# A layer of graph, attention and experts on one core: edge windows read as (src, dst) pairs and prepared in three lumps, token slots on the vector engine

## The chip, the cores and the metric

The kernel runs on one core of a Trainium2 chip. The metric is the time of one execution on the device in microseconds (us). Its engines run side by side, each from its own list of instructions, and wait for each other by semaphores: PE (TensorE, matrix products), DVE (VectorE), ACT (ScalarE), POOL (GpSimd) and SP (SyncE, which only issues DMA transfers here). ACT and POOL issue transfers too. SBUF is the memory on the core with 128 partitions, `ps` is PSUM, into which PE writes.

## The reference, cut to what matters

There are N = 6250 nodes with 256 features and 106250 directed edges (src, dst), sorted by dst. All in float32.

```python
xn = layernorm(x)
agg  = segment_sum(xn[dst_of_edge], src_of_edge, n)       # edge_index = stack([src, dst])
mean = agg / max(segment_sum(1, src_of_edge, n), 1)
gnn  = xn @ W1.T + b1 + mean @ W2.T + b2
q, k, v = xn @ Wq.T, ...                                   # 8 heads of 32
q, k = elu(q) + 1, elu(k) + 1
attn = (q @ (k.T @ v)) / max(q . sum(k), 1e-6)             # linear attention per head
x = x + gnn + attn @ Wproj.T + bproj
xf = layernorm(x);  e = argmax(xf @ router_w.T + router_b) # 32 experts, one per token
x = x + relu(relu(xf @ w1[e] + b1[e]) @ w2[e] + b2[e])
```

## The kernel before, in words

The nodes lie on 125 partitions in 50 slabs (NB, NS); slab s holds node 50 p + s on partition p. The kernel has four stages.

*Starts of the windows.* The edges are cut into NG = 49 windows, one for each 128 values of dst. Since dst is sorted, a window is a contiguous piece of the edge list, and 128 x 18 edges from its start (GE) hold it. DVE counts, for each window, the rows of 10 edges that lie below it: it takes every tenth dst of `dst_rows`, compares it with the window numbers into `below` (128 x 4116), and sums it into `row_n` (L1083 to L1090). PE adds over the partitions (L802), and DVE makes 49 starts of it (L1093, L1094). Ahead of this DVE waits for r_pad and q_c, that is for all of POOL's constants (L442 to L463).

*Slabs and routing.* This stage is a software pipeline. `run_mixed` gets stages with a lag each and runs, in step t, stage work(t - lag) of each, in the order of the list; the first `peel` steps are written out, the middle ones are a loop over two steps, the rest is written out again. All engines run the same steps and wait for each other's semaphores. A slab's work (lags AHEAD and up): DVE statistics (L1189, L1197), POOL the root (L482, L485), ACT the normalised slab (L680), PE its transpose (L828), ACT and DVE its high and low part (L686 xt_h, L1203 xt_l), PE the projections (L835), ACT and DVE keys, queries, and y (kv_act, L692 to L718; L1210; L1216), SP the store of y (L411, store_y). The buffer `yt` has two halves, and ACT's copy into it in kv_act of slab s waits for the store of slab s - 2. A window's work (lags LATE and up): one-hot block numbers, a scan and a rank for each edge, a one-hot of the rank (DVE L1141, L1149, L1158, L1164, L1170, L1180), and PE products which put the edges into their places (L809, L810, L818). With LATE = 4 window g is begun in step g + 4. 

What a window needs first is its edges. SP reads each start into a register and issues two DMAs, one of src and one of dst (L399 to L401), for all 49 windows; then the load of slabs 6 to 49 of x (L403, EARLY = 6; the statistics of slab 6 in step 7 wait for it); then the router's weights (L404, L405); then the stores of y. DVE turns the loaded edges into block numbers and values in ten operations (`prepare`, L1102 to L1112), for windows 0 to 9 at the end of step 2 and for windows 10 to 48 at the end of step 4. The queries qf_all share memory with these buffers: ACT waits for r_prep before it writes slabs 0 and 3.

*Attention and sums over edges.* DVE and PE first do the attention's second half. Then for each of 25 pairs of slabs (`block_sums`), PE builds the counts of all 49 windows from one-hot tiles that DVE makes (L1297, L1298, L915) and multiplies them with y (L925, L926). Between the one-hot tiles DVE handles the pair before: means, statistics, router choice (`choose`), pages of experts (`pages`, last operation gap_e L1394) and, at tile 19, `place` (slot_u L1400). Between pages and place POOL computes each token's slot in five operations (`slots`, L612 to L619), and after place it sends the pair's tokens to their slots in memory with two indirect DMAs (L628).

*Experts.* Tokens come back sorted by expert, 128 at a time, and pass through the two layers; POOL writes them out (L651).

## Time and profile before

| | |
|---|---|
| median of 3 runs | 1432.75 us (1432.21 to 1435.57) |
| the profiled execution | 1432.3 us, its span 1430.5 us |
| PE busy | 1261.1 us, 88% |
| DVE busy | 1111.7 us, 78% |
| ACT, POOL busy | 654.7 us and 374.5 us |
| granted TensorE clock, mean | 0.957 |

The span runs from the first to the last instruction of the profile; the time of the execution lies 1.8 us above it. The page of the profile begins so:

```profile
PE 1261.1 (88%) x9659; PEld 1136.6 (79%) x9659; DVE 1111.7 (78%) x4133; ACT 654.7 (46%) x1503; POOL 374.5 (26%) x581
PE   0106999999997999999999999999999999994995
DVE  3126999999998976888887788888788888764773
PEclk9758999999998999999999999999999999996998
DMA  3145111111118393000000000000000000042651
```

The first line gives each engine's busy time, share of the span and instructions. The others cut the span into 40 equal slices of 35.8 us: a digit is the busy share of the slice in tenths, for PEclk the granted TensorE clock, for DMA the mean share of the 16 DMA engines.

### The profile page before, as it was taken

To read this page: it belongs to the slowest core of one execution; us is meant where nothing else is said; L and a number is where in the kernel's file an instruction comes from. 1 tells how busy PE (TensorE), PEld (TensorE's weight loads), DVE (VectorE), ACT (ScalarE), POOL (GpSimd) and SP (SyncE) were. 2 spreads that over 40 slices of the span, in tenths; PEclk is the share of its full clock that TensorE was granted. 3 is DMA by queue.
4 is the path that set the end of the run, shared out by engine and by line. 5 is a ranking of instruction groups with operands and counts; after the bars stand their busy time and mean duration, and the time that the engine had idled before them with its cause. 6 is when DMAs were issued, how large, how long until landed. Compare 5 with 4: busy or idle time off the path is not lost.

```text
span 1430.5 us, 33958 instructions
## 1 busy us (share of the span) xinstructions
PE 1261.1 (88%) x9659; PEld 1136.6 (79%) x9659; DVE 1111.7 (78%) x4133; ACT 654.7 (46%) x1503; POOL 374.5 (26%) x581
## 2 busy tenths in 40 slices
PE   0106999999997999999999999999999999994995
PEld 0105888888886688999999999999999999983773
DVE  3126999999998976888887788888788888764773
ACT  1103566655651244444444444444444444442772
POOL 4002333333332000211221121221121122113776
PEclk9758999999998999999999999999999999996998
DMA  3145111111118393000000000000000000042651
GB/s 94 12 75 115 43 37 41 39 39 43 38 44 236 89 252 95 9 7 8 7 15 7 7 7 8 7 10 12 7 7 7 8 7 15 7 126 83 197 175 40
DMA packets 66748, 74.29 MB, mean 52 GB/s; under 512 B 22680, under 2 KB 50182, under 8 KB 66517
## 3 DMA queue, kind: packets, MB, share of 16 engines
q1 hardware_dynamic: 49270, 46.78, 13.1%
q0 software_dynamic: 16624, 25.78, 6.1%
q10 hardware_dynamic: 816, 1.31, 0.3%
q8 instruction: 14, 0.23, 0.1%
q14 instruction: 24, 0.20, 0.0%
HBM read 37.43 MB, written 40.44 MB: 54 GB/s over the span
## 4 chain that ended last, share of the span: by engine, by line
PE 68%; DVE 10%; issue 6%; DMA 4%; POOL 1%; DVEq 1%; ACT 0%; POOLq 0%; ACTq 0%; SPq 0%
PE ps L925 20%; PE ps L926 19%; PE ps L915 9%; PE ps L835 6%; PE ps L818 6%; DMA tokens_in<-nobody 3%; PE ps L1055 2%; DVE ohr L1180 2%; PE ps L1064 2%; DVE vals L1158 2%; PE ps L1045 1%; DVE x_sb L1327 1%; DVE den L1260 1%; PE ps L860 1%; DVE x_sb L1284 1%
## 5 line engine op out<-in xcount | busy, mean ns | idle before, releaser
L925 PE MATMUL ps<-yy,cnt_T 128*126 128x258 f32 x2450 | 662.1, 303 | 7.2 <-DVE x_sb L1327 5.7
L926 PE MATMUL ps<-yy,cnt_T 128*126 128x256 f32 x2450 | 610.4, 281 | 0.0
L745 ACT CAST cnt_T<-ps 128x512 fp32r<-128x512 f32 x625 | 358.9, 578 | 407.4 <-PE ps L915 404.6
L925 PEld LDWEIGHTS ps<-yy,cnt_T 128*126 128x126 f32 x2450 | 460.1, 188 | 16.1 <-DVE x_sb L1327 9.5
L926 PEld LDWEIGHTS ps<-yy,cnt_T 128*126 128x126 f32 x2450 | 459.7, 188 | 0.0
L1298 DVE TENSOR_SCALAR ohs<-iota_b,cols 128x256 bf16<-128x256 bf16 x1225 | 354.2, 289 | 0.0
L1297 DVE TENSOR_SCALAR oht<-iota_b,cols 128x128 bf16<-128x128 bf16 x1225 | 309.6, 253 | 10.5 <-PE ps L915 4.7
L915 PE MATMUL ps<-ohs,oht 128*128 128x256 bf16 x1225 | 237.6, 277 | 1.2 <-DVE ohs L1298 1.2
L835 PE MATMUL ps<-wkv_h,xt_h 128*125 128x512 f32 x100 | 36.9, 451 | 86.2 <-DVE xt_l L1203 57.8
L597 POOL TENSOR_SCALAR fve<-x_sb 125x1 f32<-125x1 f32 x50 | 13.7, 274 | 325.5 <-DVE x_sb L1347 285.7
L915 PEld LDWEIGHTS ps<-ohs,oht 128*128 128x128 bf16 x1225 | 76.4, 98 | 28.1 <-DVE ohs L1298 1.4
L818 PEld LDWEIGHTS ps<-vals,ohr 128*128 128x128 bf16 x882 | 80.3, 116 | 18.2 <-DVE ohr L1180 13.3
L818 PE MATMUL ps<-vals,ohr 128*128 128x50 bf16 x882 | 89.8, 272 | 3.1 <-DVE ohr L1180 0.3
L651 POOL DMA_INDIRECT out<-ys,xs x80 | 78.9, 986 | 40.3 <-DVE ys L1529 21.7
L1322 DVE TENSOR_SCALAR cm<-ps 125x2 f32<-125x2 f32 x25 | 4.0, 159 | 109.6 <-PE ps L926 109.6
L692 ACT COPY vv<-ps 125x256 f32<-125x256 f32 x50 | 18.7, 374 | 149.2 <-PE ps L835 149.2
L835 PEld LDWEIGHTS ps<-wkv_h,xt_h 128*125 128x125 f32 x100 | 15.5, 195 | 87.1 <-issue 76.4
L628 POOL DMA_INDIRECT tokens_in<-x_sb,slot_u x50 | 62.3, 1246 | 67.3 <-DVE slot_u L1400 34.3
L482 POOL TENSOR_SCALAR ve<-mv 125x2 f32<-125x2 f32 x25 | 10.1, 403 | 214.2 <-DVE mv L1197 214.2
L1180 DVE TENSOR_TENSOR ohr<-rank,iota_r 128x2304 bf16<-128x2304 bf16 x49 | 65.9, 1345 | 0.0
L612 POOL TENSOR_SCALAR over<-fresh 125x64 f32<-125x64 f32 x25 | 10.1, 405 | 196.8 <-DVE gap_e L1394 196.8
L1149 DVE TENSOR_TENSOR_SCAN pre<-restart,ohI 128x450 bf16<-128x450 bf16 x49 | 61.4, 1253 | 0.2 <-DVE ohI L1141 0.2
...
## 6 DMA issues: line engine op xcount, KB each, us to landing
...
yy<-y_table POOLq DMA_DIRECT2D x6, 1792.0 KB, 12.7
...
```

The lines of the kernel that those rows point to most:

```text
L628: gp.indirect_dma_start(tokens_in, bass.IndirectOffsetOnAxis(ap=slot_u[:, s:s + 1], axis=0), x_sb[:, s, :], None).then_inc(sc_out, 16)
L651: gp.indirect_dma_start(out, bass.IndirectOffsetOnAxis(ap=xs[:, k, t, C_ID:C_ID + 1].bitcast(U32), axis=0), ys[:, k, t, :], None, bounds_c ...
L745: act.copy(cnt_T[par][:].rearrange("p t h n -> p (t h n)"), ps[:, BANK[par], 0:(256 if par == 2 else 512)]).then_inc(a_cn, 1)
L818: mm = pe.matmul(ps[:, 7, 0:2 * NI], ohr[par][:, c // 2, :, c % 2], vals[par][:, :, :, c].rearrange("p k i -> p (k i)"), start=(c == 0), s ...
L835: mm = pe.matmul(out, t[:, par, c, :], w[:, c, :], start=(n == 0 and c == 0), stop=(n == 2 and c == 1))
L915: mm = pe.matmul(ps[:, BANK[place_of(q)], t * 256:(t + 1) * 256], oht[:, buf, t, :], ohs[:, buf, t, :], start=True, stop=True)
L925: pe.matmul(ps[0:NB + 1, 2 + h, 0:D + 2], w, yy[:, g, D:YW], start=(first and t == 0), stop=False)
L926: mm = pe.matmul(ps[0:NB + 1, 2 + h, 0:D], w, yy[:, g, 0:D], start=False, stop=(last and g == NG - 1))
L1149: v.tensor_tensor_scan(pre[par], restart, ohI[par], 0.0, ALU.mult, ALU.add).then_inc(r_pre, 1)
L1180: v.tensor_tensor(ohr[par], col, slots, ALU.is_equal).then_inc(r_ohr, 1)
L1297: v.tensor_scalar(oht[:, buf, t, :], iota_b[:, 0:128], cols[:, 0, c:c + 1], None, ALU.is_equal)
L1298: last = v.tensor_scalar(ohs[:, buf, t, :], iota_b[:], cols[:, 1, c:c + 1], None, ALU.is_equal)
```

## The change

The kernel gets one more input, `pairs`, with src and dst of an edge side by side. A window is one DMA from it; window 0 starts at edge 0 and is loaded without its start. The load of slabs 6 to 49 of x goes from SP's queue, where it stood behind the windows, to POOL's, ahead of the constants that need a wait; bias and wp go behind the windows on SP. The starts wait for three constants and not for all, and DVE halves `below` by an addition before it reduces it. LATE is 5, and `prepare` runs three times: windows 0 to 3 at the end of step 4, 4 to 11 at the end of step 7, 12 to 48 at the end of step 14; ACT waits for the last lump ahead of slab 11. Sixteen steps are written out (PEEL). `slots` moves from POOL to DVE, into `place`, in four steps (the first of two instructions).

```diff
 NR2 = NR + 1
-BEGIN = 10
-LATE = 4
+CUTS = (0, 4, 12, NG)
+LATE = 5
+PEEL = 16
 NI = NS // 2
...
-def gps_layer(nc, x, src, dst, wkv, wyz, wq, wproj, bias3, rw, rb, w1, w2, out):
+def gps_layer(nc, x, src, dst, pairs, wkv, wyz, wq, wproj, bias3, rw, rb, w1, w2, out):
...
         row_i = prep.enter_context(nc.sbuf_tensor("row_i", [128, NR], I32))
-        below = prep.enter_context(nc.sbuf_tensor("below", [128, NG * NR2], BF16))
-        src_i, dst_i, nb_i, blk_i = (prep_buffer(n, I32) for n in ("src_i", "dst_i", "nb_i", "blk_i"))
+        below = prep.enter_context(nc.sbuf_tensor("below", [128, NG * NR2], BF16))[:].rearrange("p (w k) -> p w k", w=NG)
+        prep.enter_context(nc.sbuf_tensor("first_queries", [128, 512], F32))
+        ends = prep.enter_context(nc.sbuf_tensor("ends", [128, 2 * EC], I32))[:].rearrange("p (e k) -> p e k", k=2)
+        src_i, dst_i = (ends[:, :, k:k + 1].rearrange("p e a -> p (e a)") for k in range(2))
+        nb_i, blk_i = (prep_buffer(n, I32) for n in ("nb_i", "blk_i"))
         tile_f, half_f = (prep_buffer(n) for n in ("tile_f", "half_f"))
...
             "s_rt", "s_ew", "f_st", "f_ag", "f_mean", "f_rs", "f_xf", "f_tr", "f_xt", "f_lg", "f_lb"))
-        z_out, f_top, f_oe, pe_rank, f_pg, f_up, f_slot, p_eid, p_tok = (sem(n) for n in (
-            "z_out", "f_top", "f_oe", "pe_rank", "f_pg", "f_up", "f_slot", "p_eid", "p_tok"))
+        z_out, f_top, f_oe, pe_rank, f_pg, f_up, f_slot, p_eid, v_tok = (sem(n) for n in (
+            "z_out", "f_top", "f_oe", "pe_rank", "f_pg", "f_up", "f_slot", "p_eid", "v_tok"))
         p_k, p_w, sc_out, f_nx, pe_xs, a_xs, a_wx, pe_hid, v_hid, pe_ys, v_ys = (sem(n) for n in (
...
         r_rows, r_start = sem("r_rows"), sem("r_start")
-        r_win = [sem(f"r_win{k}") for k in range(2)]
+        r_win = [sem(f"r_win{k}") for k in range(3)]
         r_oh, r_pre, pe_rk, r_prod, r_r, r_ohr, v_val, pe_rt, a_rv, r_ready = (sem(n) for n in (
...
         def _(sp):
+            def load_window(w, begin):
+                sp.dma_start(ends[:, w * GC:(w + 1) * GC], pairs[bass.ds(begin, GE), :].rearrange("(p c) k -> p c k", c=GC)
+                             ).then_inc(r_win[sum(w >= c for c in CUTS[1:])], 16)
             sp.dma_start(dst_rows[:], dst[0:128 * ER].rearrange("(p c) -> p c", c=ER)).then_inc(r_ld, 16)
...
                 sp.dma_start(x_sb[a:b, 0:EARLY, 0:D], x_v[a:b, 0:EARLY]).then_inc(s_in0, 16)
+            load_window(0, 0)
+            sp.wait_ge(r_start, 1)
+            for w in range(1, NG):
+                load_window(w, sp.value_load(starts[0:1, w:w + 1], min_val=0, max_val=E - GE))
             sp.dma_start(bias_sb[:], bias3.rearrange("a d -> () a d").to_broadcast([128, 3, D])).then_inc(s_w, 16)
             sp.dma_start(wp_sb[:], wproj.rearrange("(c p) o -> p c o", p=128)).then_inc(s_w, 16)
-            sp.wait_ge(r_start, 1)
-            for w in range(NG):
-                begin = sp.value_load(starts[0:1, w:w + 1], min_val=0, max_val=E - GE)
-                for t, a in ((src_i, src), (dst_i, dst)):
-                    sp.dma_start(t[:, w * GC:(w + 1) * GC], a[bass.ds(begin, GE)].rearrange("(p c) -> p c", c=GC)).then_inc(r_win[int(w >= BEGIN)], 16)
-            for a, b in HALVES:
-                sp.dma_start(x_sb[a:b, EARLY:NS, 0:D], x_v[a:b, EARLY:NS]).then_inc(s_in, 16)
             sp.dma_start(rw_sb[:], rw.rearrange("(c p) o -> p c o", p=128)).then_inc(s_rt, 16)
...
         def _(gp):
-            gp.memset(nobody[:], 0.0).then_inc(r_pad, 1)
             gp.memset(row_w[:], 1000.0).then_inc(r_pad, 1)
+            gp.iota(iota_w[:], [[1, NG], [0, 2]], base=0, channel_multiplier=0, allow_small_or_imprecise_dtypes=True).then_inc(r_pad, 1)
+            gp.memset(ones_f[:], 1.0).then_inc(r_pad, 1)
             gp.memset(ident[:], 0.0).then_inc(q_c, 1)
...
             gp.memset(before[:], 1.0).then_inc(q_c, 1)
-            gp.memset(ones_f[:], 1.0).then_inc(q_c, 1)
             gp.memset(restart[:], 1.0).then_inc(q_c, 1)
             gp.memset(mhalf[:], -0.5).then_inc(q_c, 1)
+            gp.memset(nobody[:], 0.0).then_inc(q_c, 1)
+            for a, b in HALVES:
+                gp.dma_start(x_sb[a:b, EARLY:NS, 0:D], x_v[a:b, EARLY:NS]).then_inc(s_in, 16)
             gp.wait_ge(q_c, 6)
...
             for t, pattern, base, mult in ((iota_b, [[1, 256]], 1, 0), (iota_r, [[1, 128], [0, 2]], 0, 0),
-                                           (iota_i, [[1, NI], [0, GC]], -NI, 0), (iota_w, [[1, NG], [0, 2]], 0, 0),
-                                           (base_f, [[128, NG]], -1, 0)):
+                                           (iota_i, [[1, NI], [0, GC]], -NI, 0), (base_f, [[128, NG]], -1, 0)):
                 gp.iota(t[:], pattern, base=base, channel_multiplier=mult, allow_small_or_imprecise_dtypes=True).then_inc(q_c, 1)
-            gp.wait_ge(r_pad, 2)
-            gp.memset(nobody[:, C_ID:C_ID + 1].bitcast(I32), NOBODY).then_inc(r_pad, 1)
+            gp.memset(nobody[:, C_ID:C_ID + 1].bitcast(I32), NOBODY).then_inc(q_c, 1)
             gp.iota(x_sb[:, :, C_ID:C_ID + 1].bitcast(I32), [[1, NS], [0, 1]], base=0, channel_multiplier=NS).then_inc(q_c, 1)
...
             low_weights()
-            run_mixed(gp, [(AHEAD, NS, of_pair(root1)), (AHEAD + 4, NS, add_root), (AHEAD + 4, NS, add_exponents)], AHEAD + 7)
+            run_mixed(gp, [(AHEAD, NS, of_pair(root1)), (AHEAD + 4, NS, add_root), (AHEAD + 4, NS, add_exponents)], PEEL)
             gp.wait_ge(s_w, 32)
...
-            def slots(g):
-                over_t = [NB, 2, NE]
-                gap_t = gap_e.rearrange("p (a e) -> p a e", a=1).to_broadcast(over_t)
-                open_t = open_e.rearrange("p (a e) -> p a e", a=1).to_broadcast(over_t)
-                gp.wait_ge(f_pg, g * 6 + 6)
-                gp.tensor_scalar(over, fresh, 0.0, None, ALU.is_ge).then_inc(p_tok, 1)
-                gp.tensor_tensor(fresh, fresh, open_t, ALU.add).then_inc(p_tok, 1)
-                gp.wait_ge(p_tok, g * 5 + 2)
-                gp.tensor_tensor(over, over, gap_t, ALU.mult).then_inc(p_tok, 1)
-                gp.wait_ge(p_tok, g * 5 + 3)
-                gp.tensor_tensor(fresh, fresh, over, ALU.add).then_inc(p_tok, 1)
-                gp.wait_ge(p_tok, g * 5 + 4)
-                gp.tensor_tensor(slot_e, fresh, oe, ALU.mult).then_inc(p_tok, 1)
             def send(g):
...
                 if g == G - 1:
-                    gp.wait_ge(p_tok, (g - 1) * 5)
+                    gp.wait_ge(v_tok, (g - 1) * 4)
                     gp.wait_ge(x1_ready, 1)
...
                     expert_ids(g - 1)
-                    slots(g - 1)
                     send(g - 1)
             expert_ids(G - 1)
-            slots(G - 1)
             send(G - 1)
...
                     act.wait_ge(p_wl, 3)
-                if isinstance(s, int) and s == 3:
+                if isinstance(s, int) and s == 11:
                     act.wait_ge(r_prep, 2)
...
             run_mixed(act, [(AHEAD + 1, NS, of_pair(norm)), (LATE + 2, NG, store_slots), (AHEAD + 3, NS, kv_act), (AHEAD + 2, NS, xt_high),
-                            (AHEAD, NS, of_pair(less_mean))], AHEAD + 7)
+                            (AHEAD, NS, of_pair(less_mean))], PEEL)
...
-            pe.wait_ge(q_c, 15)
+            pe.wait_ge(r_pad, 3)
             pe.wait_ge(r_rows, 1)
             pe.matmul(ps[0:1, 4, 0:NG], ones_f[:, 0:1], row_n[:], start=True, stop=True).then_inc(pe_rows, 1)
+            pe.wait_ge(q_c, 15)
...
             run_mixed(pe, [(LATE + 2, NG, route), (AHEAD + 5, NS, context), (AHEAD + 3, NS, kvyz), (AHEAD + 2, NS, tr), (LATE, NG, ranks)],
-                      AHEAD + 7, {LATE + NG + 2: fit})
+                      PEEL)
+            fit()
             pe.wait_ge(r_fit, 1)
...
             v.wait_ge(r_ld, 16)
-            v.wait_ge(r_pad, 2)
-            v.wait_ge(q_c, 15)
+            v.wait_ge(r_pad, 3)
             then(v.tensor_scalar(row_i[:], dst_rows[:].rearrange("p (k r) -> p k r", r=ROW)[:, :, 0:1].rearrange("p k a -> p (k a)"),
...
             over_w = [128, NG, NR2 // 2, 2]
-            then(v.tensor_tensor(below[:].rearrange("p (w k b) -> p w k b", w=NG, b=2),
+            then(v.tensor_tensor(below.rearrange("p w (k b) -> p w k b", b=2),
                                  row_w[:].rearrange("p (a k b) -> p a k b", a=1, b=2).to_broadcast(over_w),
                                  iota_w[:].rearrange("p (w a b) -> p w a b", a=1, b=2).to_broadcast(over_w), ALU.is_lt))
-            then(v.tensor_reduce(row_n[:], below[:].rearrange("p (w k) -> p w k", w=NG), mybir.AxisListType.X, ALU.add))
+            then(v.tensor_tensor(below[:, :, 0:NR2 // 2], below[:, :, 0:NR2 // 2], below[:, :, NR2 // 2:NR2], ALU.add))
+            then(v.tensor_reduce(row_n[:], below[:, :, 0:NR2 // 2], mybir.AxisListType.X, ALU.add))
             v.sem_inc(r_rows, 1)
...
-            def prepare(w0, w1):
+            def prepare(part):
+                w0, w1 = CUTS[part], CUTS[part + 1]
                 a, b = w0 * GC, w1 * GC
-                v.wait_ge(r_win[int(w0 > 0)], 32 * (w1 - w0))
+                v.wait_ge(r_win[part], 16 * (w1 - w0))
                 then(v.tensor_scalar(nb_i[:, a:b], src_i[:, a:b], (NS + 1) / 2, 1.0 / NS, ALU.add, ALU.mult))
...
-                prepare(0, BEGIN)
+                v.wait_ge(q_c, 15)
+                prepare(0)
...
-                prepare(BEGIN, NG)
+                prepare(1)
+            def third_part():
+                prepare(2)
                 v.sem_inc(r_prep, 1)
...
                           (AHEAD + 3, NS, xt_low), (LATE, NG, hot_block), (LATE + 1, NG, sum_rank), (AHEAD + 4, NS, keys), (LATE, NG, count_own), (LATE, NG, values), (LATE + 1, NG, hot_rank), (AHEAD + 4, NS, low)],
-                      AHEAD + 7, {2: first_part, 4: second_part, LATE + NG + 1: checks})
+                      PEEL, {LATE - 1: first_part, LATE + 2: second_part, LATE + 9: third_part})
+            checks()
             fit()
...
                 v.wait_ge(f_top, g * 4 + 4)
-                wait(v, p_tok, g * 5)
+                wait(v, v_tok, g * 4)
                 v.tensor_tensor(oe, of_experts(falling), of_tokens(best), ALU.is_equal).then_inc(f_oe, 1)
...
+            def slots(g):
+                open_t = of_experts(open_e)
+                v.wait_ge(f_pg, g * 6 + 6)
+                for t in range(2):
+                    last = v.scalar_tensor_tensor(over[:, t], fresh[:, t], 0.0, gap_e, ALU.is_ge, ALU.mult)
+                last.then_inc(v_tok, 1)
+                v.tensor_tensor(slot_e, fresh, open_t, ALU.add).then_inc(v_tok, 1)
+                v.wait_ge(v_tok, g * 4 + 2)
+                v.tensor_tensor(over, over, slot_e, ALU.add).then_inc(v_tok, 1)
+                v.wait_ge(v_tok, g * 4 + 3)
+                v.tensor_tensor(slot_e, over, oe, ALU.mult).then_inc(v_tok, 1)
             def place(g):
-                v.wait_ge(p_tok, g * 5 + 5)
+                slots(g)
+                v.wait_ge(v_tok, g * 4 + 4)
                 with nc.allow_low_precision(reason="slots are whole numbers below 2**14"):
...
     lay = {
-        "x": a["x"], "src": a["src"], "dst": a["dst"],
+        "x": a["x"], "src": a["src"], "dst": a["dst"], "pairs": np.stack([a["src"], a["dst"]], 1),
         "wkv": a["L0_mix_Wkv"].T, "wyz": np.concatenate([a["L0_gnn_W2"].T, a["L0_gnn_W1"].T], 1),
```

## Rows read from the trace of the kernel before

**Rows 1.** Table of stretches: stretch, length, busy us per engine (instructions), PEclk, DMA share, GB/s.
```profile
18.00:96.00 78.00, 7.16 (x24) 5.35 (x24) 7.41 (x22) 6.65 (x20) 5.20 (x7) 0.72 0.13 12
96.00:127.00 31.00, 15.29 (x88) 12.78 (x88) 19.63 (x33) 5.02 (x16) 3.36 (x4) 0.72 1.01 191
...
140.00:420.00 280.00, 276.88 (x1935) 236.33 (x1934) 279.66 (x480) 170.51 (x550) 103.19 (x131) 1.00 0.13 40
...
512.00:1284.00 772.00, 764.18 (x6472) 728.59 (x6471) 614.14 (x3120) 368.68 (x646) 143.78 (x280) 1.00 0.10 27
```

**Rows 2.** Timeline of SP's queue: start, duration, engine, line, operation, out<-in.
```profile
19.16 0.36 SPq L401 DMA_DIRECT2D dst_i<-in_dst  x1
20.28 0.33 SPq L401 DMA_DIRECT2D src_i<-in_src  x1
...
94.43 0.38 SPq L401 DMA_DIRECT2D dst_i<-in_dst  x1
94.86 16.95 SPq L403 DMA_DIRECT2D x_sb<-in_x  x2
...
116.49 314.37 SPq L411 DMA_DIRECT2D y_table<-yt  x50
```

**Rows 3.** Timeline of DVE: first and last operation of each prepare, idle in brackets.
```profile
35.26 0.25 DVE L1102 TENSOR_SCALAR nb_i<-src_i 128x180 int32<-128x180 int32 x1 [15.79 <-DMA dst_i<-in_dst]
...
38.17 0.25 DVE L1112 TENSOR_TENSOR blk<-blk,valid 128x180 bf16<-128x180 bf16 x1
...
96.17 0.53 DVE L1102 TENSOR_SCALAR nb_i<-src_i 128x702 int32<-128x702 int32 x1 [53.70 <-DMA dst_i<-in_dst]
...
102.49 0.53 DVE L1112 TENSOR_TENSOR blk<-blk,valid 128x702 bf16<-128x702 bf16 x1
```

**Rows 4.** Waits from 115 to 135 us: us in total, times, longest.
```profile
ACT yt L716 <- DMA y_table<-yt: 11.7, 1, 11.7
...
DVE st L1189 <- DMA x_sb<-in_x: 8.7, 1, 8.7
```

**Rows 5.** Timeline of DVE: xt_l of slabs 3 and 49, one idle, the checks.
```profile
130.14 0.42 DVE L1203 TENSOR_TENSOR xt_l<-ps,xt_h 128x250 fp32r<-128x250 f32 x1
...
136.63 0.63 DVE L1164 SCALAR_TENSOR_TENSOR prod<-ps,ohI 128x450 f32<-128x450 f32 x1 [0.78 <-PE ps L810]
...
424.14 0.41 DVE L1203 TENSOR_TENSOR xt_l<-ps,xt_h 128x250 fp32r<-128x250 f32 x1
...
430.29 1.06 DVE L1125 TENSOR_REDUCE good<-valid 128x1 f32<-128x882 bf16 x1
```

**Rows 6.** Timeline of the start, DVE and POOL.
```profile
6.95 0.87 DVE L1083 TENSOR_SCALAR row_i<-dst_rows 128x83 int32<-128x83 int32 x1 [6.95 <-POOL nobody L463]
...
8.25 2.42 DVE L1087 TENSOR_TENSOR below<-row_w,iota_w 128x4116 bf16<-128x4116 bf16 x1
10.71 4.44 DVE L1090 TENSOR_REDUCE row_n<-below 128x49 f32<-128x4116 bf16 x1
...
15.27 2.34 POOL L503 TENSOR_TENSOR wyz_l<-w_raw,wyz_h 128x1024 fp32r<-128x1024 f32 x1
...
15.95 1.70 DVE L1094 TENSOR_SCALAR starts<-start_f 1x49 int32<-1x49 f32 x1
```

**Rows 7.** DMA issues (out<-in, queue, count, KB, us to landing) and one POOL timeline row.
```profile
dst_rows<-in_dst SPq DMA_DIRECT2D x1, 415.0 KB, 3.9
...
yy<-y_table POOLq DMA_DIRECT2D x6, 1792.0 KB, 12.7
...
460.67 0.93 POOL L520 DMA_DIRECT2D yy<-y_table  x1 [18.70 <-DVE qs L1277]
```

**Rows 8.** Timeline of DVE behind the loop: hot_e of 125x32 twice, and slot_u.
```profile
1288.07 0.41 DVE L1374 SCALAR_TENSOR_TENSOR hot_e<-lgt,top_e,falling 125x32 f32<-125x32 f32 x2
...
1293.55 0.22 DVE L1400 TENSOR_REDUCE slot_u<-slot_e 125x2 uint32<-125x64 f32 x1 [1.96 <-POOL slot_e L619]
```

**Rows 9.** Waits from 520 to 1240 us: us in total, times, longest.
```profile
DVE cm L1322 <- PE ps L926: 97.6, 23, 5.3
```


## The prediction

> **What bounds the kernel now.** I read the table of stretches first [rows 1]. It shows three kinds of stage. From 18 to 96 us the DMA engines are 13% busy, PE has 7.16 us of work in 78 us and DVE 7.41: nobody works. From 96 to 127 us the DMA share is 1.01. From 140 to 420 us DVE is busy 279.66 of 280.00 us and PE 276.88, so both are full there and DVE is the fuller. The long stage from 512 to 1284 us is PE's: 764.18 of 772.00 us, DVE 614.14.
>
> The waits say what ends the two poor stretches. Behind 18 to 96 us stands SP's own queue [rows 2]: it loads the 49 windows one after the other, two DMAs each, and issues the last at 94.43 us. DVE waits 53.70 us for it at 96.17 [rows 3]. Only then does SP issue the large load of x (5.5 MB, slabs 6 to 49), which holds its queue for 16.95 us, and the first store of y stands behind that at 116.49. Two waits end this [rows 4]: DVE for x 8.7 us, and ACT's copy into yt for the store of y of two steps before, 11.7 us, to 128.8. ACT's wait ends last, since DVE needs what ACT does next (xt_l at 130.14 [rows 5]). I call the end of ACT's wait T; it is 128.8 us now. It falls in step 6, whose kv_act is that of slab 2. From there DVE runs step after step with no gap: xt_l of slab 3 at 130.14 and of slab 49 at 424.14, 46 steps, 6.39 us each [rows 5].
>
> **The change, part by part.**
>
> *1. The starts of the windows come earlier.* DVE's first operation now waits until 6.95 for all of POOL's constants [rows 6]; afterwards for three of them and for dst_rows, which lands 3.9 us after 0.82 [rows 7], so at 4.7: 2.2 us gained. The reduction of 4.44 us goes over half as many elements, 2.2, and an addition of half the size of the 2.42 us comparison comes in, 1.2: 1.0 gained. The operation `starts` took 1.70 us for 49 numbers, though the same operation over 128x180 took 0.25 [rows 3]; it ended at 17.65 and POOL's wyz_l, which ran beside it, at 17.61. In the new order POOL's low parts of the weights come later, so I take 0.2 for it: 1.5 gained, with 0 as the other end. The starts are ready at 17.65 - 4.7 = 12.95 (to 14.5), and SP issues as now 1.03 us after, at 14.0. The Trainium skill (SBUF — State Buffer, "Who interferes with whom") says that a VectorE operation in a two-port mode and a GpSimd instruction block each other for the whole instruction; the trace's two ends at 17.6 agree. By it the 1.5 us comes back if POOL is inside any other operation at that moment, and the sum would be 1.5 us more.
>
> *2. One DMA per window.* From the second DMA of a window to the first of the next are 20.28 - 19.16 = 1.12 us, and the pace of both together is (94.43 - 19.16)/48 = 1.57; the second DMA's share is 0.43 to 0.48 [rows 2]. With one DMA I take 1.13. Window 0 needs no start and is issued before. 48 x 1.13 = 54.2: the last issue is over at 68.2. The bounds are 1.05 and the old 1.57.
>
> *3. What stands behind the windows on SP.* The large load of x is gone to POOL. Four small loads are left (bias, wp, rw, rb), two of them moved behind the windows. Each at the 0.37 of a window's issue would be 1.5 us; rw and rb took 116.49 - 111.81 = 4.7 behind the full queue [rows 2]. I take 2.2 for the four: SP comes to the first store of y at 70.4. It lands in 12.3 us now, beside x; the nearest undisturbed transfer is dst_rows with 3.9 [rows 7], so T = 74.3. Range 70 to 80. That is 54.5 us earlier.
>
> *4. Does anything else come later than 74?* On POOL the load of x stands ahead of the constants, the low weights and the roots. POOL's own DMA of 896 rows of 2 KB held it 0.93 us [rows 7], which for these 5500 rows of 1 KB gives 5.7; SP was held 16.95 by the same load. Its transfers of 1792 KB land in 12.7, so 5.5 MB in 39: at about 42 us, well before T, so the 8.7 us wait for x goes and nothing takes its place. The weights share the DMA engines with it. In the worst case they come with the last of x at 43; then 7 us for their high and low parts (the low ones 2.5 x 2.34 [rows 6]), and three steps of 7 us: 71. All of this hides under SP's windows, with 3 us to spare in that case and some 25 in the likely one. first_part (four windows, landed near 20) and the eight windows of second_part (near 29) aren't waited for either. The third lump is used at the end of step 14, T + 50, its last window landed at 70.
>
> *5. What comes back behind T.* Before T now, both prepares were made while DVE had nothing to do. They take 3.16 us for 180 columns and 6.85 for 702 [rows 3], so 1.9 + 7.1 ns a column: 2.4 for 72, 2.9 for 144, 6.6 for 666. The first lump still lies before T. The second (end of step 7) and the third (end of step 14) lie in the stretch in which DVE has no gap: 2.9 + 6.6 = 9.5. src and dst are now read with a stride of two: nb_i, 0.53 us for 702 now, may take the 0.9 at most of a one-element-a-cycle pass, 0.4 more, which I leave to the range. Also routing runs one step later against the slabs (LATE 5, not 4), so at T one window less is done. At the end, the last full step takes 6.39 where the light one took 424.14 to 430.29 with its idle, and then a step with the routing of window 48: I count from the rows about the last slab 4.1 us more. Against it stands an idle 0.78 us of DVE in the first step behind T at 136.63 [rows 5]. Together +12.8; bounds +4 (if DVE's lumps fill idle that I don't see) and +17 (if PE's clock falls in the gap of 6.6 us: it stood at 0.72 in the idle stretches [rows 1]).
>
> *6. Sixteen steps written out, not eight.* The same instructions in the same order; no row shows a written-out step slower than a looped one. 0, at most 1 either way.
>
> *7. Slots on DVE.* Per pair of slabs POOL's five operations go and DVE gets two of 125x32 (hot_e, two such, took 0.41 [rows 8]) and three of 125x64 at about 0.2: 1.05 us. In 512 to 1284 us DVE waits 97.6 us in 23 blocks for PE's sums, 4.2 each [rows 9]; that covers 1.05, and PE, the bound there, sees nothing. Were that cover gone it would cost 25 x 1.05 = 26. Behind the loop it is on the path twice, but only the last counts, as POOL's sends fill the first: slot_u waited 1.96 us for POOL [rows 8], and 1.05 - 0.1 takes its place: -1.0.
>
> **Sum.** -54.5 + 12.8 - 1.0 = -42.7. The profiled execution has a span of 1430.5 and a time of 1432.3, so span 1387.8 and time 1389.6; the median of the runs is 0.45 above that execution: 1390.
>
> **The rivals.**
> *a. The windows keep their pace.* If a window's 1.57 us was not the two issues but the reading of the start and something per window, pairing gains nothing there: 48 x 0.43 = 20.6 us less, 1411. For it: a window costs 1.12 us of which only 0.37 is the issue. Against: the second DMA stands in the row with its own 0.38 and a start 0.43 to 0.48 after the first.
> *b. Less comes back.* DVE's lumps and the extra step cost 4 instead of 12.8, or the starts and stores are quicker: 1380. For it: PE has 1% of idle only, so the two are near each other. Against: DVE's 279.66 of 280.
> *c. POOL is held by the load of x and sets T.* From POOL's release to T are 5 us of constants (all were done at 6.95, some 2 us of them now stand ahead of the load), 6 of low weights (2.5 times the 2.34 of wyz_l [rows 6]), an estimated 3 for the first slab and three steps of 7 (6.39 and the slower clock): 35. So it decides from a release at 39 us on, and each us later is a us lost; at 60, 1411.
> *d. Slower than before, by the same place.* With 42.7 us to lose, the release has to come at 82 us, so POOL held for 79 us; one 20% later, at 98, gives 1449. For it: no row shows POOL with a load of 5500 rows, and 0.93 us per 896 rows may hide work done behind the issue. Against: the same load held SP 16.95, and POOL's transfers land at 141 GB/s. The Trainium skill (SBUF — State Buffer, "SBUF: two separate sides") warns of this place: a DMA issued from GpSimd has its descriptors written by GpSimd, which VectorE's two-port operations lock out. By it the load would be late by DVE's busy time at most, and no run here shows a POOL load beside such operations; that DVE is busy 7.41 us in 18 to 96 us speaks for a small price.
>
> **How the numbers follow.** Forecast 0.72 (1382 to 1398), a 0.08, b 0.06, c 0.09, d 0.03, and 0.02 for something that eats the gain just to nothing. Range 1379 to 1408: it holds the forecast, b nearly whole and half of c. What a measurement of this kernel can tell from no change is about 0.3%, 4 us: faster 0.95, same 0.02, slower 0.03.
>
> **What would show it.** Right: SP's window issues 1.13 us apart and over near 68; ACT's wait at yt for the y store ends at 71 to 78; DVE prepares of about 2.4, 2.9 and 6.6 us, the last about 50 us behind T, PE idle beside it; the step again 6.39; the routing's end (fits) near 390; the main stage as long as now, with DVE waiting about 3 us a block; slot_u with no wait for POOL. Wrong: POOL's low weights ending past 40 us, or kv_act of slab 2 waiting for PE and not for the store; a window pace near 1.57; a step that isn't 6.39; PE waiting for DVE's one-hot tiles in the main stage.

## The result and the profile after

The changed kernel takes 1392.82 us (median of 4 runs, 1391.65 to 1398.33), the kernel before in the same comparison 1433.14 us (1432.21 to 1435.57): ratio 0.9724, 95% interval 0.9695 to 0.9753, so 40 us faster. The profiled execution has a span of 1390.2 us (before 1430.5) at a mean granted clock of 0.96. The forecast was 1390 with a range of 1379 to 1408.

The table of stretches of the kernel after (columns as in [rows 1]):
```profile
14.00:72.00 58.00, 21.41 (x92) 17.09 (x92) 16.21 (x40) 12.58 (x37) 12.31 (x13) 0.75 0.58 99
...
110.00:380.00 270.00, 260.29 (x1805) 222.64 (x1804) 267.48 (x457) 157.71 (x510) 96.01 (x122) 0.98 0.13 39
...
474.00:1245.00 771.00, 764.33 (x6476) 729.32 (x6475) 627.82 (x3239) 368.90 (x647) 108.58 (x165) 1.00 0.10 27
```
Before, 18 to 127 us was the poor part: 78 us with nobody at work, then 31 us of loading x. Now one poor stretch of 58 us is left, the full stretch of the steps begins some 50 us earlier, and in it DVE is still the engine that is nearly always busy (267.48 of 270). PE is now 10 us short of full there; 6.9 of them are one wait behind the third prepare, below. In the main stage POOL has lost 35 us and DVE has gained 14, while PE's busy time is the same (764.18 and 764.33).

SP's queue, the answer to [rows 2]:
```profile
2.31 67.70 SPq L398 DMA_DIRECT2D ends<-in_pairs  x49
...
72.09 0.72 SPq L417 DMA_DIRECT2D y_table<-yt  x2
```
The row with x49 runs from window 0, which needs no start, to the last issue at 70.01. The first y store leaves at 72.09 where it left at 116.49. POOL's timeline and ACT's show the load of x and the end of the wait that I called T:
```profile
2.94 2.90 POOL L458 DMA_DIRECT2D x_sb<-in_x  x2
...
77.69 0.37 ACT L706 CAST yt<-ps 125x256 fp32r<-125x256 f32 x1 [31.51 <-DMA y_table<-yt]
```
T is at 77.69, before at 128.8: 51.1 us earlier. ACT waits for the same thing as before, the store of y of two steps ago; only its cause sits earlier in SP's queue.

DVE's timeline, the answer to [rows 3] and [rows 5]: the first and last operation of the three prepares, then xt_l of slab 49 and the first check:
```profile
29.43 0.20 DVE L1095 TENSOR_SCALAR nb_i<-ends 128x72 int32<-128x72 int32 x1 [5.63 <-DMA ends<-in_pairs]
...
32.59 0.20 DVE L1105 TENSOR_TENSOR blk<-blk,valid 128x72 bf16<-128x72 bf16 x1
...
84.34 0.22 DVE L1095 TENSOR_SCALAR nb_i<-ends 128x144 int32<-128x144 int32 x1
...
87.01 0.23 DVE L1105 TENSOR_TENSOR blk<-blk,valid 128x144 bf16<-128x144 bf16 x1
...
132.28 0.85 DVE L1095 TENSOR_SCALAR nb_i<-ends 128x666 int32<-128x666 int32 x1
133.17 1.26 DVE L1096 SCALAR_TENSOR_TENSOR tile_f<-nb_i,ends 128x666 f32<-128x666 int32 x1
...
139.12 0.51 DVE L1105 TENSOR_TENSOR blk<-blk,valid 128x666 bf16<-128x666 bf16 x1
...
384.12 0.41 DVE L1201 TENSOR_TENSOR xt_l<-ps,xt_h 128x250 fp32r<-128x250 f32 x1
393.50 1.06 DVE L1123 TENSOR_REDUCE good<-valid 128x1 f32<-128x882 bf16 x1
```
The lumps take 3.4, 2.9 and 7.35 us. A step without one is as long as before (6.77 and 5.98 us in turn); the step with the third lump takes 14.36. From xt_l of slab 49 to the check are 9.38 us, before 6.15. The check came at 430.29 and comes at 393.50: 36.8 us of the 51.1 are left there. Behind it 3.5 more are gained, of which 1.0 is the slots (experiment 1); the rest is scatter.

### The profile page after: what moved, and what is told of

Its sections match the earlier page's. It is cut to its first block, busy times and chain, and to the rows that moved or that the text cites. A ratio compares the mean times of both kernels' runs of the same rounds, so it can differ in the third digit from the quotient of the medians.

```text
span 1390.2 us, 33789 instructions
## 1 busy us (share of the span) xinstructions
PE 1265.4 (91%) x9659; PEld 1141.4 (82%) x9659; DVE 1127.9 (81%) x4269; ACT 654.6 (47%) x1503; POOL 342.1 (25%) x458
## 4 chain that ended last, share of the span: by engine, by line
PE 75%; DVE 10%; issue 6%; DVEq 1%; POOL 1%; DMA 0%; ACT 0%; POOLq 0%; ACTq 0%
PE ps L917 22%; PE ps L918 21%; PE ps L907 9%; PE ps L826 6%; PE ps L809 6%; PE ps L1047 3%; PE ps L1056 3%; DVE ohr L1178 2%; DVE vals L1156 2%; PE ps L1037 2%; DVE den L1259 1%; DVE x_sb L1326 1%; PE ps L851 1%; PE ps L927 1%; PE ps L894 1%
## 5 line engine op out<-in xcount | busy, mean ns | idle before, releaser
L1297 DVE TENSOR_SCALAR ohs<-iota_b,cols 128x256 bf16<-128x256 bf16 x1225 | 350.3, 286 | 0.0
L1296 DVE TENSOR_SCALAR oht<-iota_b,cols 128x128 bf16<-128x128 bf16 x1225 | 314.1, 257 | 10.5 <-PE ps L907 4.7
L641 POOL DMA_INDIRECT out<-ys,xs x80 | 78.3, 979 | 40.3 <-issue 20.7
L826 PE MATMUL ps<-wkv_h,xt_h 128*125 128x512 f32 x100 | 37.3, 456 | 42.9 <-ACT xt_h L676 30.9
L498 POOL TENSOR_TENSOR x_sb<-x_sb,z 125x256 f32 (+1 forms) x50 | 38.0, 760 | 97.4 <-ACT z L708 97.4
L504 POOL TENSOR_TENSOR qf_all<-qf_all,qx 125x256 f32 (+1 forms) x50 | 54.8, 1097 | 0.0
L826 PEld LDWEIGHTS ps<-wkv_h,xt_h 128*125 128x125 f32 x100 | 15.7, 198 | 44.1 <-ACT xt_h L676 32.5
## 6 DMA issues: line engine op xcount, KB each, us to landing
x_sb<-in_x POOLq DMA_DIRECT2D x1, 4928.0 KB, 31.9
```

What stands on the lines that cost most here:

```text
L641: gp.indirect_dma_start(out, bass.IndirectOffsetOnAxis(ap=xs[:, k, t, C_ID:C_ID + 1].bitcast(U32), axis=0), ys[:, k, t, :], None, bounds_c ...
L826: mm = pe.matmul(out, t[:, par, c, :], w[:, c, :], start=(n == 0 and c == 0), stop=(n == 2 and c == 1))
L1296: v.tensor_scalar(oht[:, buf, t, :], iota_b[:, 0:128], cols[:, 0, c:c + 1], None, ALU.is_equal)
L1297: last = v.tensor_scalar(ohs[:, buf, t, :], iota_b[:], cols[:, 1, c:c + 1], None, ALU.is_equal)
```

## The experiments

Experiments 1 to 9 change the kernel after, experiment 10 the version of experiment 9. Times are read in two ways: the total, and the points T (end of ACT's wait at yt), check (DVE's first `good`, where routing ends), last `cr` (the end of the main stage) and first `xsn` (the start of the expert stage) of one profiled execution. The points are needed, since what lies behind `xsn`, the expert stage, took from 120.65 to 126.9 us in executions in which its code was the same (section on the hardware).

**1. The slots on POOL again.** The five operations of before are back in POOL's program, the four on DVE go.
```
-                slots(g)                      # DVE, four operations
-                v.wait_ge(v_tok, g * 4 + 4)
+                v.wait_ge(v_tok, g * 5 + 5)   # POOL has slots(g), five operations
```


> The changed kernel with the slots back on POOL in five operations, everything else as changed. Theory (slots on DVE are hidden in the main stage and save about 1 us behind it): the main stage is as long as in the changed kernel, DVE waits for PE's sums about 4.2 us a block and not 3.6, slot_u waits about 2 us for POOL again, and the span is 1 to 1.5 us longer, near 1391.5. Rival (the move costs or gains something in each of the 25 blocks, by DVE's and POOL's operations meeting): the stage differs by 3 us or more, one way or the other.

Measured: 1400.34 us in one run, span 1398.3. DVE's timeline of this kernel, the last `cr` and `slot_u` of the last pair:
```profile
1248.23 0.17 DVE L1340 RECIPROCAL cr<-cm 125x2 f32<-125x2 f32 x1
...
1263.29 0.22 DVE L1416 TENSOR_REDUCE slot_u<-slot_e 125x2 uint32<-125x64 f32 x1 [1.96 <-POOL slot_e L626]
```
and the same two of the kernel after:
```profile
1245.93 0.17 DVE L1323 RECIPROCAL cr<-cm 125x2 f32<-125x2 f32 x1
...
1259.99 0.22 DVE L1413 TENSOR_REDUCE slot_u<-slot_e 125x2 uint32<-125x64 f32 x1
```
15.06 against 14.06 us: the slots' move is worth 1.0 us, as the prediction had it. The bracket shows the wait of 1.96 us that it removes; DVE's own operations (0.29, 0.22, 0.22 and 0.22 us) take its place. From the end of routing (`cx`) to the last `cr` this kernel takes 849.6 us, the kernel after 848.3, and experiments 2 to 10, which all have the slots on DVE, 848.8 to 850.2: the main stage doesn't see where the slots are. Of the 8 us in the span 4.2 lie in the expert stage, so the total can't decide this.

**2. Windows by two loads, as before.** All else of the change stays.
```
-                sp.dma_start(ends[:, w * GC:(w + 1) * GC], pairs[bass.ds(begin, GE), :]...
+                for t, a in ((src_i, src), (dst_i, dst)):
+                    sp.dma_start(t[:, w * GC:(w + 1) * GC], a[bass.ds(begin, GE)]...
```


> The changed kernel with two DMAs per window (src and dst apart, as before). Theory (SP's queue of windows sets T, one issue is 0.43 us): the window loop is 48 x 0.43 = 20.6 us longer, ACT's wait at yt ends at 77.7 + 20.6 = 98, the third prepare is 0.7 us shorter (no stride of two), span near 1410, ratio to the kernel before 0.986. Rival (reading the start paces the loop and the second issue hides): span within 5 us of 1390.

Measured: 1428.26 us, ratio to before 0.9947 (0.9929 to 0.9965). SP's timeline of this kernel:
```profile
35.96 4.65 SPq L399 DMA_DIRECT2D ends<-in_src  x1
...
99.78 0.38 SPq L399 DMA_DIRECT2D ends<-in_dst  x1
...
102.24 0.73 SPq L418 DMA_DIRECT2D y_table<-yt  x2
```
T is at 108.78, 31.1 us later than after, where some 20 were expected. The windows take 85.5 us from 14.25 to the last issue, against 55.4 when paired. With no large load beside them a window costs 1.57 us with two DMAs [rows 2] and 1.10 with one (experiment 3): 0.47 a window or 22 us of the 30 are the second issue, as rival a had to deny. The other 8 are a thing that I had not priced: five issues of 1.56 to 4.65 us instead of 0.36, 11 us too much in all, four of them while POOL's load of x is in flight. The paired version, with half as many DMAs, has two such issues (1.68 and 2.17) and loses some 3 us so. Against the kernel before, T is 20.0 us earlier here, the check 5.9 and the median time 6.6: most of the 20 pays for what comes back behind T, which this version has too.

**3. The load of x on SP behind the windows.** POOL's `dma_start` of x goes, the same two stand on SP between the windows and bias.
```
-                gp.dma_start(x_sb[a:b, EARLY:NS, 0:D], x_v[a:b, EARLY:NS]).then_inc(s_in, 16)
+                sp.dma_start(x_sb[a:b, EARLY:NS, 0:D], x_v[a:b, EARLY:NS]).then_inc(s_in, 16)
```


> The changed kernel with the load of slabs 6 to 49 of x on SP, behind the windows, as before. Theory (POOL's load lies wholly under the windows; on SP it holds the queue 17 us and delays the store of y): the first store is issued near 89, ACT's wait ends near 101, windows land in 1.7 us and first_part starts some 6 us earlier without any use, span 1412 to 1416. Rival (the load beside the windows costs as much as it hides, by slower windows and weights): ACT's wait ends before 90, span under 1400.

Measured: 1424.28 us, ratio 0.9933 (0.9908 to 0.9959). SP's timeline:
```profile
2.31 66.12 SPq L398 DMA_DIRECT2D ends<-in_pairs  x49
68.48 16.76 SPq L409 DMA_DIRECT2D x_sb<-in_x  x2
...
91.62 20.42 SPq L419 DMA_DIRECT2D y_table<-yt  x3
```
T is at 104.96, 27.3 us later and 4 beyond the 101 expected; the profiled execution, the quickest of its runs, has a span of 1418.3, 2.3 beyond the most that I had expected. The load holds SP 16.76 us, as the 16.95 of [rows 2], and it held POOL 2.90: the same bytes, another queue. Behind it the four small loads take 6.3 us instead of 2.1, which I had not counted, and the store lands 13.3 us after its issue. The row with x49 gives the other side: the windows are over 1.6 us sooner, though the first that needs a start is issued 1.4 us later (15.62 against 14.26; the section on the prediction says why). Without the load beside them 48 windows take 52.8 us, with it 55.7: it costs them 2.9 us. The DMA view from 14 to 30 us, first of the kernel after (issues: count, KB each, median us to landing), shows why:
```profile
ends<-in_pairs SPq DMA_DIRECT2D x14, 18.0 KB, 15.8
```
and of this kernel:
```profile
ends<-in_pairs SPq DMA_DIRECT2D x13, 18.0 KB, 1.6
```
A window of 18 KB lands 15.8 us after its issue beside POOL's load, 1.6 without it. That is the wait of 5.63 us of the first prepare above; in this kernel that prepare starts at 22.01 instead of 29.43. It costs nothing as long as it lies in a stretch that waits for T anyway; in experiment 9 it doesn't.

**4. Routing one step behind the slabs less.** Is the longer way from the last slab to the check the price of LATE 5?
```
-LATE = 5
+LATE = 4
-   PEEL, {LATE - 1: first_part, LATE + 2: second_part, LATE + 9: third_part})
+   PEEL, {LATE - 1: first_part, LATE + 3: second_part, LATE + 10: third_part})
```


> The changed kernel with LATE = 4: routing is one step earlier against the slabs; the first lump is prepared at the end of step 3, the other two at the ends of steps 7 and 14 as in the changed kernel. Theory (the later routing leaves one window more behind the store's wait, which shows at the end of the steps): from xt_l of slab 49 to the checks 6.2 us and not 9.4, T unchanged at about 77.7, routing over 3.2 us earlier. Rival (the extra window hides in PE's work at the end): less than 1 us.

Measured: 1394.19 us in one run. The two rows of DVE:
```profile
384.69 0.41 DVE L1201 TENSOR_TENSOR xt_l<-ps,xt_h 128x250 fp32r<-128x250 f32 x1
390.83 1.06 DVE L1123 TENSOR_REDUCE good<-valid 128x1 f32<-128x882 bf16 x1
```
6.14 us, as before; after 9.38. T came 0.7 us later (78.40), and still the check is 2.7 earlier. The term exists and is 3.2 us, not the 4.1 that I had counted.

**5. Prepare in the gap.** 36 windows (648 columns) are prepared before T, where DVE waits, 9 (162 columns) in step 14.
```
-CUTS = (0, 4, 12, NG)          LATE + 2: second_part
+CUTS = (0, 4, 40, NG)          LATE + 1: second_part
```


> The changed kernel with the cuts at windows 4 and 40 and the second prepare at the end of step 6, so that 36 windows are prepared while DVE waits for ACT and the store of y, and 9 windows at the end of step 14. Theory (DVE has no gap in the steps, so a prepare there costs its whole length): 10.3 us of prepares behind the wait become about 3.3, T stays at 77.7, span 7 us shorter, near 1383. Rival (PE and DVE are so even that a prepare is half hidden in PE's side, or the longer wait for windows moves T): span within 3 us of 1390.

Measured: 1394.58 us, ratio 0.9713 (0.9696 to 0.973): no better than the kernel after as a whole. At the check it is 4.7 us ahead (388.79), at the first `xsn` 3.3 (1266.25), and the expert stage then took 6.1 us longer. So the rival's number for the span came (1393.0), but not by its mechanism: of the 7 us 4.7 are there at the check, and they were lost in a stage that the edit doesn't touch. Of the 2.3 that are missing at the check, 1.6 are waits of DVE for PE in the steps behind T (`prod` for ps), 3.6 us here and 2.0 in the kernel after. DVE's big lump in this kernel:
```profile
61.66 0.50 DVE L1095 TENSOR_SCALAR nb_i<-ends 128x648 int32<-128x648 int32 x1 [14.57 <-DMA ends<-in_pairs]
62.20 0.83 DVE L1096 SCALAR_TENSOR_TENSOR tile_f<-nb_i,ends 128x648 f32<-128x648 int32 x1
...
67.63 0.49 DVE L1105 TENSOR_TENSOR blk<-blk,valid 128x648 bf16<-128x648 bf16 x1
```
It takes 6.46 us, and the formula of the prediction, 1.9 + 7.1 ns a column, gives 6.5. The operations that read `ends` with a stride of two are as quick here as those beside them that don't, so the stride costs nothing. In the kernel after nb_i and tile_f took 0.85 and 1.26 us. The difference is POOL, whose timeline there has
```profile
132.04 0.73 POOL L498 TENSOR_TENSOR x_sb<-x_sb,z 125x256 f32<-125x256 f32 x1 [1.77 <-ACT z L708]
132.73 0.99 POOL L504 TENSOR_TENSOR qf_all<-qf_all,qx 125x256 f32<-125x256 f32 x1
```
nb_i, issued at 132.28, ends 0.5 us after about 132.63, and tile_f 0.83 after about 133.6: each ends as if it had begun when an operation of POOL was nearly or quite over. The same two were slow in this kernel's small lump too (0.60 and 0.74 us for 162 columns at 130.47, with POOL's pair beside it, against 0.22 and 0.31 for 144 in the kernel after at 84.34, with POOL idle). And the first lump of 72 columns takes 3.36 us in the kernel after, where POOL's pair runs beside it from 31.10 to 32.50, and 2.41 in experiment 3, where it doesn't. The Trainium skill (SBUF — State Buffer, "Who interferes with whom") says that VectorE and GpSimd share one pair of ports and that, where both want it, the later instruction is blocked until the other is through. The trace agrees: 0.35 and 0.4 us, and none where POOL rests.

**6. The four small loads behind the first two y stores.**
```
+            for s in range(2):
+                store_y(s, s)
             sp.dma_start(bias_sb[:], ...)      # and wp, rw, rb
-            run(sp, NS, [(0, store_y)])
+            run(sp, NS - 2, [(0, lambda s, par: store_y(s + 2, par))])
```


> The changed kernel with the loads of bias, wp, rw and rb issued behind the stores of y of slabs 0 and 1 and not ahead of them. Theory (T = end of the windows + four issues + the landing of the store, which stands behind 0.6 MB of loads): the store is issued 2.0 us earlier and lands in about 4 and not 5.6, so ACT's wait ends near 74, 3.7 us earlier. Rival (the store's landing is its own, not the loads'): 2.0 us earlier.

Measured: 1398.45 us in one run, with the expert stage at 126.9, the longest of all. T is at 74.93, 2.8 us earlier: 1.5 through the earlier issue (70.57) and 1.2 through the landing, 4.4 us instead of 5.6. That lies between the theory's 3.7 and the rival's 2.0, so the loads ahead of the store are a part of its landing. At the check only 1.0 is left of it; DVE waits 1.46 us for PE up to 99.36 (`prod` for ps), which no step of the kernel after does there.

**7. The y store in two.** 112 and 13 partitions instead of 125.
```
-   sp.dma_start(y_v[:, bass.ds(s, 1), :], yt[:, par:par + 1, :]...
+   for a, b in HALVES:                      # (0, 112), (112, 125)
+       sp.dma_start(y_v[a:b, bass.ds(s, 1), :], yt[a:b, par:par + 1, :]...
```


> The changed kernel with each store of y issued as two, 112 partitions and 13, as the loads of x are. Theory (a store over 125 partitions runs on few of the 16 DMA engines, by the DMA share of about 0.3 while it alone runs, and so lands late): the landing goes from 5.6 us to 4 or less, ACT's wait ends near 76. Rival (the landing is set by the loads ahead and by writing memory): the wait ends within 0.5 us of 77.7. The steps keep 6.39 us either way.

Measured: 1396.62 us in one run, T at 76.44. The table of stretches between the first store's issue and T, of the kernel after:
```profile
72.10:77.70 5.60, 0.00 (x0) 0.00 (x0) 0.00 (x0) 0.01 (x1) 0.00 (x0) 0.50 0.53 162
```
and of this kernel:
```profile
72.90:76.40 3.50, 0.00 (x0) 0.00 (x0) 0.00 (x0) 0.00 (x0) 0.00 (x0) 0.50 0.92 280
```
Landing falls from 5.6 to 3.5 us and the DMA share rises from 0.53 to 0.92: a store of 125 partitions leaves engines unused. A store of the kernel after that is alone on the queue, in the middle of the steps, shows how many:
```profile
233.00:234.00 1.00, 1.00 (x6) 0.82 (x5) 1.00 (x3) 0.00 (x0) 0.00 (x0) 1.00 0.31 94
```
The share of 0.31 is that of 5 engines of 16. The Trainium skill (DMA: Bandwidth & Descriptors, "Why a DMA increments its semaphore by 16 and not by 1") says that a transfer is spread over the largest number of engines up to 16 that divides its outermost size; by that rule 125 partitions go to 5 engines, 112 to 16 and 13 to 13. The trace agrees: 0.31 for the lone store of 125, and in the two stretches above, with the four loads beside the stores, 0.53 without the split and 0.92 with it. T gains 1.25 us, as SP issues the first store 0.84 later here (72.93), and the check 1.4.

**8. y stores between the windows.** Behind the loads of windows 20, 29, 35 and 41 SP issues the stores of y of slabs 0 to 3, one behind each.
```
+STORES_AT = (20, 29, 35, 41)
             # in the loop over the windows
+                if w in STORES_AT:
+                    store_y(STORES_AT.index(w), STORES_AT.index(w) % 2)
-            run(sp, NS, [(0, store_y)])
+            run(sp, NS - 4, [(0, lambda s, par: store_y(s + 4, par))])
```


> The changed kernel with the stores of y of slabs 0 to 3 issued between the window loads, after windows 20, 29, 35 and 41, as soon as they can be ready. Theory (between 49 and 79 us nothing is missing but SP's turn for the first store of y): ACT's wait at yt nearly goes, xt_l of slab 3 comes near 50 and not at 79, windows are all in before the third prepare, span 27 to 30 us shorter, near 1362, ratio to the kernel before near 0.953. Rival (the windows or the load of x take the place of the wait): xt_l of slab 3 later than 65.

Measured: 1376.15 us (1373.93 to 1378.08), ratio to before 0.9594 (0.9567 to 0.9621), 16.7 us faster than the kernel after. SP's timeline and one row of ACT's:
```profile
14.26 22.68 SPq L399 DMA_DIRECT2D ends<-in_pairs  x20
37.04 2.91 SPq L409 DMA_DIRECT2D y_table<-yt  x1
...
82.63 0.37 ACT L709 CAST yt<-ps 125x256 fp32r<-125x256 f32 x1 [7.27 <-DMA y_table<-yt]
```
xt_l of slab 3 comes at 46.98 instead of 79.07, 32.1 us earlier, and the rival is refuted. The span is 17.5 us shorter, where 27 to 30 were expected. At slab 49 (361.08) 23.0 of the 32.1 are left: the long wait has become five short ones, 14.8 us together, the longest 7.3 for the store of slab 4, which again stands behind all windows (issued at 77.03). At `xsn` it is 21.5 ahead, and the expert stage gives 4 back (124.7).

**9. A fifth store between, and LATE 4.**
```
+STORES_AT = (20, 29, 35, 41, 44)
-LATE = 5
+LATE = 4                        # with the two lines of experiment 4
             # the loop over the windows as in experiment 8, and behind the small loads
-            run(sp, NS, [(0, store_y)])
+            store_y(5, 1)
+            run(sp, NS - 6, [(0, lambda s, par: store_y(s + 6, par))])
```


> The version meant to beat both: a fifth y store goes between the windows (before window 44, about 71 us, when ACT has slab 4 ready at 70.6), and routing starts at step 4 instead of 5. Theory (the stores were queued behind the windows on SP, and behind the loop the step is bound by DVE): ACT's last wait for a store, 7.3 us at 75 to 82 us with four stores between, is gone, so xt_l of slab 49 comes at 355 instead of 361.1; the distance from it to the routing's check is 6.2 instead of 9.4, so that check is at 361 instead of 370.4 and the time is 1376.15 - 9.3 = 1367, with 3 either way for the expert stage. Rival (DVE is the bound already from 42 us on, busy 26.8 of 28 us, so that a wait of ACT costs nothing): xt_l of slab 49 stays at 360 to 361 and only the routing step's 3 us come: 1373.

Measured: 1371.5 us (median of 5, 1369.14 to 1372.23), ratio to before 0.9562 (0.9548 to 0.9576). It beats both kernels, and yet the rival's number (1373) is nearer than the theory's. The waits of ACT from 40 to 100 us of this kernel have
```profile
ACT yt L710 <- DMA y_table<-yt: 6.6, 3, 3.0
```
so the 7.3 us is gone, but xt_l of slab 49 moved only from 361.08 to 359.80. The stretches say why; experiment 8 has
```profile
70.00:110.00 40.00, 33.27 (x218) 28.06 (x217) 31.45 (x55) 19.69 (x65) 12.38 (x17) 0.91 0.19 53
```
and this kernel
```profile
70.00:110.00 40.00, 39.27 (x263) 33.22 (x263) 38.14 (x64) 23.59 (x77) 13.66 (x19) 0.96 0.23 64
```
DVE did 6.7 us more work in 70 to 110, as the theory wants. But slab 3 came 5.5 us later than in experiment 8 (52.49). The reason stands at the first prepare, which with LATE 4 lies ahead of xt_l of slab 0:
```profile
29.21 0.20 DVE L1099 TENSOR_SCALAR nb_i<-ends 128x72 int32<-128x72 int32 x1 [8.74 <-DMA ends<-in_pairs]
```
In experiment 8 xt_l of slab 0 comes at 23.5, here at 32.5. Of these 9.0 us 3.5 come back by slab 3, since in experiment 8 the first prepare lies among these steps; the other 5.5 take most of the 6.8 that the steps from slab 3 to slab 49 gain. The theory had missed that LATE 4 brings a wait for windows forward, ahead of xt_l of slab 0. The routing step's 3 us came in full (359.80 to the check at 365.95).

**10. POOL's load of x behind its first low part of the weights.** As experiment 9, with the load moved out of the first windows' way.
```
-            gp.dma_start(x_sb[a:b, EARLY:NS, 0:D], ...)   # ahead of the constants
                     gp.tensor_tensor(l, w, h.bitcast(F32), ALU.subtract).then_inc(p_wl, 1)
+                    if k == 0:
+                        gp.dma_start(x_sb[a:b, EARLY:NS, 0:D], ...)
```


> The version with five stores between and LATE 4, with POOL's load of x issued behind its first low part of the weights (at 16.3 us) instead of at 2.9. Theory (what is left to gain there is the first prepare, which stands ahead of xt_l of slab 0 and waits 8.7 us, to 29.2, for windows that land in 15.8 us beside the load of x): the windows 0 to 3 land by 20, the first prepare starts at about 23 (POOL's other low parts and its first root come 2.9 us later), xt_l of slab 0 at 26 instead of 32.5, and as DVE has no gap behind it, xt_l of slab 49 at 354 to 356 instead of 359.8 and the time is near 1366. Rival (the load only moves the trouble: x or later windows and y stores are late beside it, or issues on SP are held up): the first steps gain and lose it again before slab 10, slab 49 stays at 359 to 361 and the time at 1371.

Measured: 1370.46 us (median of 5, 1369.39 to 1374.30), ratio to before 0.9554 (0.9532 to 0.9576): no difference from experiment 9 that can be told. DVE's timeline:
```profile
29.67 0.20 DVE L1100 TENSOR_SCALAR nb_i<-ends 128x72 int32<-128x72 int32 x1 [7.76 <-DMA ends<-in_pairs]
```
The rival's numbers are right (slab 49 at 361.26, the time at 1371), and issues on SP were held up as it says: 21 windows issued by 41.64, by 36.99 in experiment 9. But the first steps didn't gain and lose; they gained nothing, with xt_l of slab 0 at 32.93 instead of 32.48. The load left POOL at 14.77 (2.91 us for its two issues), still 1.1 us ahead of the first window that needs a start, and the first prepare waited nearly as long as before. That window is issued at 15.90 and not at 14.26, since POOL's constants and low weights, no longer behind the load, now run beside DVE's work on the starts (the section on the prediction). Whether a load issued later still, or in pieces, would free these 8 us was not tried. These two versions, 1370.5 and 1371.5 us, are the fastest of the study, 21 to 22 us ahead of the kernel after.

## Why the prediction held, point by point

**The starts.** Predicted 14.0 for the first issue that needs a start, measured 14.26, in part by luck: two parts missed in opposite directions. `starts` took 1.13 us where I took 0.2 (1.70 before). DVE's row is
```profile
12.08 1.13 DVE L1086 TENSOR_SCALAR starts<-start_f 1x49 int32<-1x49 f32 x1
```
It ends at 13.21, and POOL's memset of vv beside it (12.65, 0.52 us) at 13.17. The warning weighed in step 1, that the time comes back if POOL is inside any operation at that moment, was the truer one; 0.9 of the 1.5 us came back. Experiments 3 and 10 repeat it with another operation of POOL: there `starts` ends at 14.60 and 14.86, and POOL's wkv_l at 14.56 and 14.83.

Against it stands 0.5 us that I had not foreseen. DVE's first two operations together take 0.69 us, 1.24 before, since POOL sits in the load of x from 2.94 to 5.84 and runs nothing of its own beside them. DVE's first operation in the kernel after, and in experiment 3, where POOL has no such load:
```profile
4.63 0.42 DVE L1074 TENSOR_SCALAR row_i<-dst_rows 128x83 int32<-128x83 int32 x1 [4.63 <-DMA dst_rows<-in_dst]
```
```profile
4.58 1.25 DVE L1074 TENSOR_SCALAR row_i<-dst_rows 128x83 int32<-128x83 int32 x1 [4.58 <-DMA dst_rows<-in_dst]
```
The second ends at 5.83, POOL's iota_r beside it at 5.79; the next one takes 0.87 and ends at 6.75, POOL's iota_i at 6.69. So the first issue that needs a start comes at 15.62 there and at 15.90 in experiment 10: 1.4 to 1.6 us of what the starts gained hang on where POOL's load stands, a link between two parts of the change that the prediction didn't have.

**One DMA per window.** Predicted 1.13 us a window and the end at 68.2; the end is at 70.01, 1.16 a window over 48. Experiment 3 shows the loop without x beside it: 1.10 a window, so the base figure was slightly high (1.4 us over 48), and 2.9 us is POOL's load in the same DMA engines, which the sum had left out. Rival a (1411) is refuted by experiment 2: the second DMA costs 22 us, and 8 more come with it.

**Behind the windows on SP.** Four loads predicted 2.2, measured 2.1. The store's landing was the larger miss: 3.9 predicted from the load of dst_rows, 5.6 measured. Experiment 6 gives 1.2 of the 1.7 to the four loads issued just ahead, and experiment 7 shows that the store's shape alone can be worth 2.1. The row I borrowed was a load without company; nearest in size was not nearest in circumstances. T was predicted at 74.3, measured 77.7: 0.3 from the start, 1.5 from the loop, -0.1 from the loads, 1.7 from the landing.

**Nothing else later than T.** Right. POOL was held 2.90 us, not the estimated 5.7, its low weights were done at 19.8, x was complete 31.9 and 36.6 us after its issues; ACT's wait at T names y_table alone. Rivals c and d needed a release at 39 and 82 us, it was at 5.8. Of the lock-out by VectorE that rival d names nothing shows in how long POOL was held: 2.90 us with DVE's row_i and row_w beside the issues, 2.91 in experiment 10.

**What comes back.** From T to the end of routing 12.8 us more predicted, 14.3 measured. The first lump took 3.4 and not 2.4, with POOL beside it, and lies ahead of T, where it costs nothing. The second lump was 2.9 as predicted. The third was sized 6.6 and took 7.35: its formula was right (experiment 5), POOL beside it was missing, and the stride of two, which I had left to the range with 0.4, costs nothing. The extra routing step took 3.2 and not 4.1 (experiment 4). The rest of the 14.3 is in the steps: from xt_l of slab 3 to slab 49 are 305.05 us, before 294.00. The two steps with lumps (9.27 and 14.36 in place of 6.4) are 10.8 more, the step behind the third lump (7.64) 1.3 more, and the others together 1.1 less. In that step the danger that the prediction kept for the end of its range came true in small: PE had waited 6.9 us, its clock fell, and DVE waited for it. The stretch behind the lump, and DVE's row:
```profile
139.70:147.00 7.30, 5.68 (x19) 4.76 (x20) 6.33 (x12) 1.93 (x6) 0.00 (x0) 0.57 0.02 4
```
```profile
147.85 0.63 DVE L1162 SCALAR_TENSOR_TENSOR prod<-ps,ohI 128x450 f32<-128x450 f32 x1 [1.65 <-PE ps L801]
```
At a mean granted clock of 0.57, most of it at the lower level of 1.2 GHz, the 18 matmuls of L826 take 5.81 us, in a later step at 1.00 3.47. Rival b (4 instead of 12.8) is refuted by the same rows; experiment 5 gets 4.7 us back by moving most of the lumps ahead of T.

**Slots.** Predicted -1.0 and 0 in the main stage; experiment 1 shows both. DVE's waits from 482 to 1202 us, the answer to [rows 9]:
```profile
DVE cm L1321 <- PE ps L918: 83.3, 23, 5.3
```
3.6 us a block instead of 4.2, where I had written about 3.

**The sum.** -51.1 + 14.3 - 3.5 = -40.3 against -54.5 + 12.8 - 1.0 = -42.7. The two misses ahead of the check make 4.9 us; 2.5 of it is offset behind it by the scatter of the later stages, which no step of the change explains. That the forecast of 1390 lies within 3 us of the median is to that extent luck; the mechanism, SP's list of windows and the store behind it, is shown by experiments 2, 3 and 8.
